# One fused cross-attention and FFN kernel: picks on another engine, a shorter chain of maxima, q copied in quarters, two residual pairs on VectorE, a new order

## The edit

- The row picks are made by VectorE, no longer by POOL. Spreading them for tiles 4 to 7 and placing the identity move to VectorE too. The memset of the warm tile, which was first on VectorE, stands behind the hidden steps and the picks. POOL sets the scan constants ahead of the row constants.
- ScalarE normalises three tiles of q instead of four, and VectorE five. q is transposed into four PSUM banks in pairs of tiles, and copied in quarters, two by each engine.
- The second part of the maxima is written straight into its rows of n01 by VectorE; the tile nd and ScalarE's copy from it are gone. POOL makes a low copy from the maxima and their first part. The parts of a move from VectorE to ScalarE (part 0) and POOL (the rest). log_d adds the maxima first and a's parts after them.
- Weighing the heads and the residual of pairs 2 and 3 are done by VectorE.
- Nineteen warm matmuls instead of fifteen run ahead of q, two more behind it. Half of centre_v stands ahead of the gates, half behind. The fillers of the middle are 8 between the second and the third group of weights and 2 behind the first x turn, where there were 4 and 5.
- All five lists are in a new order: w_round 0 and 1 ahead of the first C product, the copies of the transposed weights behind the first two magic_x, the table load of silu ahead of the squares of pairs 2 and 3, and others.

```diff
...
+X_POOL = 2
 WARM = 14
-Q_SCALAR = 4
+Q_SCALAR = 3
...
+        def wait_x1(eng, u):
+
+            if u < X_POOL:
+                eng.wait_ge(s_x1p, u + 1)
+            else:
+                eng.wait_ge(s_x1v, u + 1 - X_POOL)
...
             def max_low(_):
-                pool.wait_ge(s_nd, 1)
-                g.tensor_copy(n1[:], nd[:]).then_inc(s_n1lo, 1)
+
+                pool.wait_ge(s_mx, 1)
+                pool.wait_ge(s_n0, 1)
+                g.tensor_tensor(n1[:], mx[:], n01[0:S], ALU.add).then_inc(s_n1lo, 1)
 
             def minus_m(_):
                 pool.wait_ge(s_n1lo, 1)
-                pool.wait_ge(s_n0, 1)
-                g.tensor_tensor(res[:], n01[0:S], n1[:], ALU.add).then_inc(s_res, 1)
+                g.tensor_tensor(res[:], n01[0:S], n1[:], ALU.subtract).then_inc(s_res, 1)
                 pool.wait_ge(s_res, 1)
...
+            def a_rest(_):
+                pool.wait_ge(s_a, 1)
+                pool.wait_ge(s_p0, 1)
+                g.tensor_tensor(pd[:], av[:], p01[0:S], ALU.subtract).then_inc(s_pd, 1)
+
+            def a_part1_low(_):
+                pool.wait_ge(s_pd, 1)
+                g.tensor_copy(p1[:], pd[:]).then_inc(s_p1lo, 1)
+
+            def a_part2(_):
+                pool.wait_ge(s_p1lo, 1)
+                g.tensor_tensor(p2[:], pd[:], p1[:], ALU.subtract).then_inc(s_p2, 1)
...
-                    (row_constants, 0), (row_picks, 0), (scan_constants, 0), (clear_v, 0), (constants, 0), (pad_h, 0),
-                    (spread_gates, 0), (spread_gates, 1), (mask_k, 0), (mask_k, 1), (spread_picks, 2),
-                    (spread_picks, 3), (max_low, 0), (w_scale, 0), (minus_m, 0), (w_rows, 0), (w_rows, 1),
-                    (w_rows, 2), (w_scale, 1), (w_grid, 0), (w_grid, 1), (weigh_heads, 0), (weigh_heads, 1),
-                    (residual, 0), (residual, 1), (w_grid, 2), (w_scale, 2), (w_quant, 0), (w_quant, 1), (w_quant, 2),
-                    (weigh_heads, 2), (weigh_heads, 3), (residual, 2), (residual, 3), (x_grid, 0), (x_quant, 0),
-                    (x_grid, 1), (x_quant, 1), (x_grid, 2), (x_quant, 2), (x_grid, 3), (x_quant, 3), (h_grid, 0),
-                    (h_grid, 1), (h_quant, 0), (h_quant, 1), (h_grid, 2), (h_grid, 3), (h_quant, 2), (h_quant, 3),
-                    (h_grid, 4), (h_grid, 5), (h_quant, 4), (h_quant, 5), (h_grid, 6), (h_quant, 6),
+                    (scan_constants, 0), (row_constants, 0), (clear_v, 0), (pad_h, 0), (constants, 0),
+                    (spread_gates, 0), (spread_gates, 1), (mask_k, 0), (mask_k, 1), (w_rows, 0), (w_rows, 1),
+                    (a_rest, 0), (a_part1_low, 0), (a_part2, 0), (max_low, 0), (minus_m, 0), (w_grid, 0), (w_rows, 2),
+                    (w_scale, 0), (w_scale, 1), (weigh_heads, 0), (residual, 0), (weigh_heads, 1), (residual, 1),
+                    (w_grid, 1), (w_grid, 2), (w_quant, 0), (w_scale, 2), (w_quant, 1), (w_quant, 2), (x_grid, 0),
+                    (x_quant, 0), (x_grid, 1), (x_quant, 1), (x_grid, 2), (x_quant, 2), (x_grid, 3), (x_quant, 3),
...
+            def a_part0(_):
+
+                act.wait_ge(s_a, 1)
+                a.activation(p01[0:S], av[:], ACT.Copy).then_inc(s_p0, 1)
...
                     (spread_picks, 0), (spread_picks, 1), (ln1_log, 0), (ln1_rstd, 0), (q_norm, 0), (ln1_log, 1),
-                    (q_norm, 1), (ln1_rstd, 1), (q_norm, 2), (q_norm, 3), (place_identity, 0), (mask_k, 1),
-                    (copy_qT, 0), (abs_f, 0), (exp_f, 0), (log_f, 0), (place_v, 0), (place_v, 1), (place_v, 2),
-                    (a_part1, 0), (max_part1, 0), (place_v, 3), (exp_d, 0), (exp_d, 1), (exp_m, 0), (exp_d, 2),
-                    (square_w, 0), (square_w, 1), (copy_em, 0), (exp_d, 3), (magic_w, 0), (magic_w, 1), (exp_d, 4),
-                    (squares, 0), (square_norm, 0), (square_w, 2), (squares, 1), (square_norm, 1), (head_log, 0),
-                    (head_scale, 0), (head_log, 1), (head_scale, 1), (magic_w, 2), (exp_d, 5), (exp_d, 6), (exp_d, 7),
-                    (centre_x, 0), (centre_x, 1), (ln2_log, 0), (squares, 2), (square_norm, 2), (squares, 3),
-                    (square_norm, 3), (head_log, 2), (head_scale, 2), (centre_x, 2), (head_log, 3), (head_scale, 3),
-                    (centre_x, 3), (copy_weights, 0), (copy_weights, 1), (square_x, 0), (ln2_log, 1),
-                    (copy_weights, 2), (magic_x, 0), (square_x, 1), (ln2_rstd, 0), (ln2_rstd, 1), (magic_x, 1),
-                    (centre_x, 4), (centre_x, 5), (ln2_log, 2), (ln2_log, 3), (centre_x, 6), (centre_x, 7),
-                    (ln2_rstd, 2), (ln2_rstd, 3), (copy_xqT, 0), (silu_table, 0), (square_x, 2), (square_x, 3),
...
+                    (ln1_rstd, 1), (q_norm, 1), (q_norm, 2), (copy_qT, 0), (copy_qT, 2), (place_v, 0), (mask_k, 1),
+                    (place_v, 1), (abs_f, 0), (exp_f, 0), (log_f, 0), (place_v, 2), (a_part0, 0), (square_w, 0),
+                    (a_part1, 0), (place_v, 3), (square_w, 1), (exp_d, 0), (magic_w, 0), (exp_d, 1), (exp_m, 0),
+                    (exp_d, 2), (exp_d, 3), (copy_em, 0), (magic_w, 1), (square_w, 2), (squares, 0), (square_norm, 0),
+                    (exp_d, 4), (head_log, 0), (head_scale, 0), (squares, 1), (square_norm, 1), (head_log, 1),
+                    (head_scale, 1), (exp_d, 5), (exp_d, 6), (magic_w, 2), (exp_d, 7), (centre_x, 0), (centre_x, 1),
+                    (centre_x, 2), (centre_x, 3), (ln2_log, 0), (ln2_log, 1), (squares, 2), (square_norm, 2),
+                    (squares, 3), (square_norm, 3), (head_log, 2), (head_scale, 2), (square_x, 0), (ln2_rstd, 0),
+                    (head_log, 3), (magic_x, 0), (head_scale, 3), (ln2_rstd, 1), (square_x, 1), (magic_x, 1),
+                    (copy_weights, 0), (copy_weights, 1), (copy_weights, 2), (copy_xqT, 0), (centre_x, 4),
+                    (centre_x, 5), (ln2_log, 2), (ln2_log, 3), (ln2_rstd, 2), (centre_x, 6), (centre_x, 7),
+                    (ln2_rstd, 3), (silu_table, 0), (silu_gate, 0), (square_x, 2), (copy_xqT, 1), (magic_x, 2),
...
+            def row_picks(_):
+
+                dve.wait_ge(s_ident, 2)
+                v.tensor_tensor(pick[:], ident[:, 0:S], ident[:, S:P], ALU.add).then_inc(s_pick, 1)
+
+            def spread_picks(r):
+
+                dve.wait_ge(s_pick, 1)
+                cut = slice(2 * r * NH, 2 * (r + 1) * NH)
+                v.tensor_copy(rows[0:S, cut], pick[0:S, cut].unsqueeze(2).broadcast_to([S, 2 * NH, S])).then_inc(s_rowv, 1)
+
+            def place_identity(_):
+
+                dve.wait_ge(s_ident, 2)
+                v.tensor_copy(a2[S:P].rearrange("p (b s) -> p b s", s=S),
+                              ident[S:P, S:P].unsqueeze(1).broadcast_to([S, 2, S])).then_inc(s_a2i, 1)
...
             def max_rest(_):
+
                 dve.wait_ge(s_n0, 1)
-                v.scalar_tensor_tensor(out=nd[:], in0=mx[:], scalar=-1.0, in1=n01[0:S], op0=ALU.mult, op1=ALU.subtract
-                                       ).then_inc(s_nd, 1)
+                v.scalar_tensor_tensor(out=n01[S:P], in0=mx[:], scalar=-1.0, in1=n01[0:S], op0=ALU.mult, op1=ALU.subtract
+                                       ).then_inc(s_n1, 1)
...
+            def weigh_heads(u):
+
+                dve.wait_ge(s_att, u + 1)
+                dve.wait_ge(s_w, 16)
+                v.tensor_tensor(x1[:, 2 * u:2 * u + 2], att[:, u].rearrange("p (t h) d -> p t (h d)", t=2),
+                                wn_row.unsqueeze(1).broadcast_to([P, 2, E]), ALU.mult).then_inc(s_attv, 1)
+
+            def residual(u):
+                dve.wait_ge(s_attv, u + 1 - X_POOL)
+                v.tensor_tensor(x1[:, 2 * u:2 * u + 2], x_all[:, 2 * u:2 * u + 2], x1[:, 2 * u:2 * u + 2], ALU.add
+                                ).then_inc(s_x1v, 1)
...
-                    (clear, 0), (spread_hidden, 0), (ln1_stats, 0), (ln1_mean, 0), (ln1_stats, 1), (ln1_shift, 0),
-                    (ln1_mean, 1), (ln1_apply, 4), (ln1_apply, 5), (ln1_apply, 6), (ln1_apply, 7), (ones_v, 0),
-                    (copy_qT, 1), (mask_k, 0), (w_max, 0), (w_wide, 0), (w_max, 1), (w_max, 2), (below_zero, 0),
-                    (decay, 0), (decay, 1), (a_rows, 0), (a_part0, 0), (running_max, 0), (a_rest, 0), (max_part0, 0),
-                    (max_rest, 0), (a_part1_low, 0), (a_part2, 0), (w_inverse, 0), (w_wide, 1), (w_wide, 2),
-                    (w_inverse, 1), (w_inverse, 2), (c_product, 0), (c_product, 1), (c_product, 2), (w_round, 0),
-                    (w_round, 1), (c_product, 3), (normaliser, 0), (normaliser_done, 0), (normaliser, 1),
-                    (normaliser_done, 1), (variance, 0), (variance, 1), (scale_heads, 0), (scale_heads, 1),
-                    (w_round, 2), (c_product, 4), (c_product, 5), (ln2_stats, 0), (c_product, 6), (ln2_mean, 0),
-                    (c_product, 7), (normaliser, 2), (ln2_stats, 1), (normaliser_done, 2), (x_max, 0),
```

(112 more changed lines are left out.)

82 lines of the change are left out of this document (25 added, 57 removed).

## The computation

```python
def reference(x, ctx, gates, w_gate, w_up, w_down):       # x, ctx: 128 x 64 x 128 f32
    x = x + mlstm_attention(layernorm(x), ctx, ctx)       # 8 heads of 16
    return x + ffn(layernorm(x))

def mlstm(q, k, v, i, f):                                 # per head, S = 64
    cs = cumsum(log_sigmoid(f)); log_D = tril(cs[:, None] - cs[None, :] + i[None, :])
    m = max(log_D, -1); D = exp(log_D - m)
    C = (q @ k.T / sqrt(16)) * D
    n = maximum(abs(sum(C)), exp(-m))
    return headwise_layernorm(C / (n + 1e-6) @ v) * weight

def ffn(x):                                               # I = 352
    return fp4_linear(silu(fp4_linear(x, w_gate)) * fp4_linear(x, w_up), w_down)

def fp4_linear(x, w):                                     # both rounded to FP4 in blocks of 16
    return quant_dequant(x) @ quant_dequant(w).T
```

## The kernel as it stood

| | |
|---|---|
| time, median of 2 | 66.94 us (66.70 to 67.18) |
| profiled execution, its own time | 66.77 us |
| span of that execution, slowest core (core 7) | 65.1 us; the cores 62.4 to 65.1 us |
| mean granted TensorE clock | 0.947 on cores 3 and 7, 0.973 on core 2, 0.997 to 1.000 on the others |
| PE busy | 53.7 us (83%) |
| DVE busy | 51.7 us (79%) |
| ACT busy | 46.5 us (71%) |
| POOL busy | 44.1 us (68%) |

### Its profile

How to read it: one execution, slowest core, us unless ns; L and a number is a source line. 1 busy time by engine, 2 the same in 40 slices (tenths; PEclk the granted TensorE clock), 3 DMA queues, 4 the chain that set the end, 5 groups by cost and what they waited for, 6 DMA issues and landing times.

```text
span 65.1 us, 1965 instructions; the slowest of 8 cores (62.4 to 65.1 us)
## 1 busy us (share of the span) xinstructions
PE 53.7 (83%) x666; PEld 38.1 (59%) x666; DVE 51.7 (79%) x176; ACT 46.5 (71%) x123; POOL 44.1 (68%) x71
## 2 busy tenths in 40 slices
PE   3999949999999699977898269979996993699950
PEld 1333339898789598965552145545354772589940
DVE  1668488699699868999997495399999999999630
ACT  5495990668798998567958998558948996498700
POOL 5995369961799756999995940394594589996000
PEclk9999999999999999999559955899999999999999
DMA  0889950000000000000000000000000000002231
GB/s 0 250 124 269 256 205 0 10 0 0 0 15 0 10 0 0 15 5 0 0 0 0 0 0 0 0 0 10 0 0 0 0 0 0 5 0 81 81 112 49
DMA packets 1593, 2.44 MB, mean 37 GB/s; under 512 B 176, under 2 KB 944, under 8 KB 1584
## 3 DMA queue, kind: packets, MB, share of 16 engines
q1 hardware_dynamic: 1584, 2.32, 13.3%
HBM read 1.80 MB, written 0.52 MB: 36 GB/s over the span
## 4 chain that ended last, share of the span: by engine, by line
PE 31%; DVE 23%; ACT 13%; issue 12%; POOL 9%; DMA 6%; SPq 1%; POOLq 0%
DMA x_all<-x 6%; DVE ps_logits L865 5%; PE ps L1106 4%; DVE ps_logits L871 4%; PE ps_logits L1149 3%; POOL wy L386 3%; PE ps_logits L1021 3%; PE ps L1149 3%; PE ps L1004 3%; PE ps L991 3%; DVE hs L894 3%; POOL x L399 3%; PE ps_logits L1156 3%; PE ps L1139 2%; PE ps_logits L1086 2%
## 5 line engine op out<-in xcount | busy, mean ns | idle before, releaser
L426 POOL TENSOR_TENSOR hg<-hs,hw 128x352 bf16<-128x352 f32 x7 | 6.4, 931 | 3.3 <-DVE hs L894 3.3
L1106 PE MATMUL ps<-wT,xqT 128*128 128x352 f32 x16 | 7.2, 570 | 1.2 <-ACT xqT L592 1.2
L966 PE MATMUL ps_logits<-warm 128*128 128x512 bf16 x15 | 6.3, 613 | 1.0 <-DVE warm L675 1.0
L792 DVE SCALAR_TENSOR_TENSOR C<-ps_logits,D 128x512 f32<-128x512 f32 x8 | 5.4, 680 | 0.7 <-ACT D L532 0.5
L412 POOL TENSOR_TENSOR xg<-xs,xw 128x256 bf16<-128x256 f32 x4 | 2.9, 726 | 4.4 <-ACT xw L588 4.3
L532 ACT ACTIVATE D<-ps 128x512 f32<-128x512 f32 x8 | 4.8, 594 | 1.2 <-PE ps L1054 1.2
L1071 PE MATMUL ps<-vbd,C 128*64 128x34 f32 x128 | 4.8, 224 | 0.9 <-DVE C L792 0.9
L599 ACT ACTIVATE silu<-ps,rstd 128x352 f32<-128x352 f32 (+2 forms) x9 | 4.4, 523 | 1.6 <-PE ps L1106 1.6
L1120 PE MATMUL ps_logits<-wT,xqT 128*128 128x352 f32 x14 | 5.3, 487 | 0.1
L434 POOL TENSOR_TENSOR hq<-hg,hsz 128x352 f32<-128x352 bf16 x7 | 5.4, 785 | 0.1
L1071 PEld LDWEIGHTS ps<-vbd,C 128*64 128x64 f32 x128 | 4.3, 138 | 1.4 <-DVE C L792 1.3
(11 more groups left out here) (144 smaller groups left out, 164.0 us busy)
## 6 DMA issues: line engine op xcount, KB each, us to landing
wall_wn<-wts SPq DMA_DIRECT2D x1, 640.0 KB, 7.1
x_all<-x SPq DMA_DIRECT2D x2, 256.0 KB, 3.5
ctx_T<-ctxT SPq DMA_DIRECT2D x2, 256.0 KB, 5.3
out<-out_sb SPq DMA_DIRECT2D x3, 128.0 KB, 1.8
out<-out_sb SPq DMA_DIRECT2D x2, 64.0 KB, 1.6
pk<-pack SPq DMA_DIRECT2D x1, 90.0 KB, 4.9
```

Source lines behind the costliest of these rows:

```text
L426: g.tensor_tensor(hg[t % RING][:, cut], hs[t % RING][:, cut], hw[t % RING][:, cut], ALU.subtract).then_inc(s_hg, 1)
L792: v.scalar_tensor_tensor(out=C[t % RING][:].rearrange("p a b s -> p a (b s)"), in0=lgs[:, :, (t % 4) * 2 * S:(t % 4 + 1) * 2 * S], scalar= ...
L966: te.matmul(WARMUP[:], warm[:], warm[:].unsqueeze(1).broadcast_to([P, 4, P]), start=True, stop=True)
L1106: te.matmul(GG[t][:, 0:I], xqT[:, t, :], wT[:, 0, 0:I], start=True, stop=True).then_inc(s_gate, 1)
```

## Measured

Run time went up by 2.5%.

The kernel after takes 68.10 us (median of 11 runs, 67.81 to 68.66) against 67.14 us (median of 10, 66.11 to 67.74). The ratio is 1.0248, with a 95% interval of 1.0182 to 1.0314: slower beyond the noise, though the interval leaves open whether by more than 2%. The medians are over all runs; the ratio is over fast runs alone, without those in which the cores of one die show a lower clock and take longer, as most runs of the kernel before do. The profiled execution took 68.61 us, its slowest core spans 66.1 us.

What follows compares the result with a forecast made beforehand. Core 7 was taken as bound by dependences, no engine full. 66.9 + 2.3 - 0.3 - 1.2 - 0.8 - 1.8 - 0.2 = 64.9 us, plus some 0.6 us kept back by nearly full engines, gave 65.5 us; range 63.6 to 67.6 us.

Steps and rivals of the forecast that it cites:

- a loss of 2.3 us up to the gates' end: Front: later fillers, turning and copying q, and half of centre_v end the gates at 13.5 to 14.5 us, not 11.8.
- a shorter chain of maxima: Behind the gates: without POOL's cast and ScalarE's copy, the chain returns about 0.3 us.
- 1.2 + 0.8 + 1.8 for the middle: Middle: w_rounds in a wait 1.2 us, POOL no longer pacing 0.8 us, first xq earlier 1.8 us.
- 0.2 for the FFN: FFN: VectorE's work unchanged in amount, a gain of 0.2 us counted.
- 0.6 for full engines: From 25 to 34 us: VectorE and ScalarE, nearly full, keep back some 0.6 us of the gain.
- The late fillers: Front: the warm tile's memset ends near 3.2 us, so nineteen fillers start late and end at 9.3 us.
- the 9.3 us that the sum took: Front: end of nineteen fillers, their pitch halving after about 4 us as on core 4; 11.3 us without that.
- the other case, half pitch throughout: Front: fillers stay at 0.43 us pitch on the slowest core, losing 4 us, kernel 68.4 us; any slower outcome: chance 0.16.
- placing the rounding of the weights in a wait: Middle: two w_rounds, 1.71 us between C products, move ahead of all C products into a wait: 1.2 us back.
- POOL's lighter list: Middle: POOL spreads no picks, starts weight rows 3 us earlier and stops pacing residual 0 and the weights: 0.8 us.
- x1 of pairs 2 and 3 on VectorE: Middle: weighing and residual leave POOL; with weight copies behind the first magic, first xq comes about 1.8 us earlier.
- the expected 1.6 us: Middle: weighing and residual of pairs 2 and 3 take VectorE about 1.6 us, in its idle time.

## Looking back

### Why the prediction was wrong

The prediction said 65.5 us, faster, and the kernel takes 68.10 us against 67.14 us, slower. It counted a loss of 2.3 us up to the gates' end and a gain of 3.7 us behind it (0.3 for a shorter chain of maxima, 1.2 + 0.8 + 1.8 for the middle, 0.2 for the FFN, less 0.6 for full engines). The loss was 2.7 us; of the gain 0.5 us came.

**The main cause of the slowdown is the front: the gates end 2.7 us later on the average core and 3.7 us later on the slowest, and what the new order gives back behind them is much less.** The gates are the small matmuls that wait for q and feed VectorE's decay rows. Their mean end over the cores: 11.74 us before, 14.48 us after. The memset of the warm tile, on which TensorE's fillers (matmuls that only keep it busy) wait, had been moved behind two other VectorE steps. With VectorE setting the tile first again, the only edit, the gates end at 13.33 us and the kernel takes 66.80 us instead of 68.10 us; its cores at full clock span 64.0 us instead of 65.3 us. With the first gate matmuls' waits moved out of their loop as well the gates end at 12.50 us, the kernel takes 66.42 us and full-clock cores 63.6 us. So these two edits give back 1.7 of the 2.5 us that full-clock cores had lost (62.8 to 65.3 us). That 66.42 us lies 0.8 us below the kernel before on the same chip (67.24 us) is due to that kernel's lower clock: at full clock it is 0.9 us quicker. The last 0.76 us up to the gates' end belong to what else stands ahead of them, among it two fillers and half of centre_v (1.08 us from its first start to the gates'); that part is read from the rows and wasn't tried.

**The late fillers were foreseen, and their mechanism was right.** The prediction put the gates' end at 13.5 to 14.5 us. In the profiled execution seven cores measured 13.98 to 14.74 us, core 7 15.48 us. That core had the longest span: 14 of its 19 fillers ran at the half-clock pitch of 0.43 us, where the other cores had 6 to 10, so its fillers ended at 10.53 us instead of the 9.3 us that the sum took. The sum used one core's pace for the slowest core. The prediction named the other case, half pitch throughout, a loss of 4 us in front and 68.4 us. Its own sum gives 67.2 us with that loss, so that the measured 68.10 us lies near 68.4 us is luck. The Trainium skill (TensorE: Matmul & The Clock Gate, Part 1) gives starts 426.7 ns apart for 512 columns on the gated clock and 215.7 ns at full clock, and says that the number of slow matmuls at a kernel's start varies from run to run; the trace agrees with both: the starts are 0.427 and 0.216 us apart, and core 0 had 9 slow fillers in the changed kernel and 14 with the tile first and the waits once.

**A cost of 0.8 us in the gates was missing.** Each of the first 32 gate matmuls carried one semaphore wait before and two after, since q's halves are now copied by two engines. They took 0.87 us before and 1.50 to 1.65 us after, although both semaphores had been reached: on core 7 the last quarter of q was copied at 11.87 us, and they started at 12.85 us. With the two waits placed once ahead of them they took 0.90 us. The second wait is part of the change, and the prediction gave it no price.

**The middle was the step that failed: 1.2 + 0.8 + 1.8 us were expected from placing the rounding of the weights in a wait, from POOL's lighter list and from x1 of pairs 2 and 3 on VectorE, and with all that lies behind the gates 0.5 us stayed.** On core 0, at full clock, counted from the gates' end, the fourth C product came 1.1 us earlier (expected 0.3 + 1.2 us) and the first xq 2.3 us earlier (expected, with all the terms up to it, 4.1 us). The first h_product came only 0.8 us earlier, and the span ended 0.6 us earlier. These gains belong to pairs 0 and 1. ScalarE's list has the table load of silu behind the centring of pairs 2 and 3, and their x1 came no earlier than before (22.9 against 22.8 us behind the gates). The timeline of ScalarE on core 0 after:

```profile
38.92 0.35 ACT L577 ACTIVATE ps<-x,mv 128x128 f32<-128x128 f32 x1
39.21 0.19 ACT L566 ACTIVATE rstd<-lnv 128x2 f32<-128x2 f32 x1
39.42 1.28 ACT L648 ACT_TABLE_LOAD   x1
40.71 0.55 ACT L604 ACTIVATE silu<-ps,rstd 128x352 f32<-128x352 f32 x1
```

The first gate matmul on that core had started at 37.45 us; silu waits for the centring, the reciprocal deviations and 1.28 us of table. That x1 of pair 3 paces this stage is shown by moving pairs 2 and 3 back to POOL: x1 came 1.8 to 2.1 us later, the first h_product 1.75 to 2.05 us later, and the kernel was 2.2 us slower. The prediction added gains of successive stages as if they lay on one chain; they lay on two, and the slower one, through the heads of pairs 2 and 3 on VectorE, had gained nothing. VectorE has no idle time there in which to do the added weighing: it was busy for 4.79 of the 5.00 us from 18.0 us behind the gates in the kernel before already, and the four added instructions took 2.3 us, not the expected 1.6 us. Core 0 after, from 18.0 us behind the gates (columns: stretch, length, then busy us and count of PE, its loads, DVE, ACT, POOL, the granted clock, DMA share, GB/s):

```profile
32.50:37.50 5.00, 3.65 (x20) 1.79 (x19) 5.00 (x19) 4.43 (x18) 3.11 (x4) 1.00 0.00 0
37.50:41.30 3.80, 2.99 (x10) 1.58 (x10) 3.25 (x14) 3.77 (x11) 1.35 (x2) 1.00 0.00 0
```

VectorE is busy 5.00 of 5.00 us while the heads of pairs 2 and 3 are scaled and weighed.

**The shorter chain of maxima returned nothing, and what came back ahead of the first D is a side effect of the late gates.** The prediction gave that chain 0.3 us. From the end of VectorE's scans of the gates to the first D took 3.39 us before and 3.53 us after, on every core. D came earlier behind the gates since the two scans took 0.47 us instead of 1.38 us in the mean. VectorE, then POOL, on core 7 of the kernel before, and VectorE on core 7 after:

```profile
13.00 1.36 DVE L731 TENSOR_TENSOR_SCAN cs<-fm,lg 64x64 f32<-64x64 f32 x2 [0.41 <-ACT lg L508]
...
12.04 2.01 POOL L331 COPY rows<-pick 64x1024 bf16<-64x1024 bf16 x2
...
16.67 0.47 DVE L752 TENSOR_TENSOR_SCAN cs<-fm,lg 64x64 f32<-64x64 f32 x2 [0.41 <-ACT lg L513]
```

Before, the scans ran beside POOL's copies; in the changed kernel POOL's steps are done when the late gates let them start. With the gates moved forward again they met POOL's weight rows and took 0.96 us, and 0.34 of the 0.83 us that moving the waits had gained were gone.

**The FFN's 0.2 us of gain were 0.2 to 0.6 us of loss.** From the first h_product to the end the five full-clock cores took 23.2 to 23.6 us before, the seven after 23.8 to 23.9 us.

**The clock was left out, and it hid part of the loss.** The kernel before has cores at a lower clock in nearly every execution: those with a mean granted clock below 0.96 span 65.0 us against 62.8 us for those at 0.99 or more. Core 7 before and after, in the stretches where TensorE makes the first gates:

```profile
38.00:40.00 2.00, 1.98 (x4) 1.23 (x5) 1.41 (x7) 1.99 (x4) 0.16 (x1) 0.50 0.00 0
...
38.00:40.00 2.00, 1.85 (x7) 1.06 (x6) 1.93 (x11) 1.89 (x9) 0.44 (x1) 1.00 0.00 0
```

The first is the kernel before: the clock is at 0.50, that is 1.2 GHz, behind a TensorE gap of 1.35 us and another of 0.74 us. The second is the kernel after, at 2.4 GHz. So the change made cores at full clock 2.5 us slower (62.8 to 65.3 us in the median), and the kernel's time, which is that of the slowest core, rose by only 1.0 us in the medians, since the slowest core had about 2.2 us of lower clock to lose. What avoids the fall isn't the new placing of the middle fillers by itself: put alone into the kernel before it left 15 of 40 cores below 0.96 and took 67.83 us, against 66.75 us. It hangs on the place of x1 of pairs 2 and 3 as well: with those pairs 1.8 to 2.1 us later, on POOL, 15 of 32 cores fell below 0.96. That place alone doesn't explain it, as their x1 came as early behind the gates in the kernel before. Which gap decides is open.

### What to carry to other kernels

- Before an engine's list is reordered, look at what stands ahead of the small steps that start another engine: a memset of 0.11 us, put behind 1.5 us of copies, held TensorE for 2.2 us and cost 1.3 us of kernel time (68.10 against 66.80 us). Fillers that run ahead of work are work too, once they start late.
- A gain in one stage reaches the end only if the last input of the next stage gains as well: follow each input of the step where the chains join (here the first silu: a gate matmul, and a table load behind the last pairs), and add up each chain by itself.
- On eight cores the slowest core's clock is part of its time: read the granted clock of each core first, and compare full-clock cores with one another. Here the best variant of the new front looked 0.8 us faster than the kernel before by the median time and was 0.9 us slower at full clock.

### What the hardware showed that I had not expected

- **A second wait on every matmul cost 20 to 24 ns each**, even with its semaphore already reached: 32 small matmuls took 1.50 to 1.65 us with two waits each, 0.87 us with one each (kernel before) and 0.90 us with none.
- **POOL and VectorE hold each other up.** The same memset of vbd took 1.90 us before, when VectorE was not copying, and 2.98 us after, beside the copy of the hidden steps (1.62 to 2.91 us). The first addition of minus_m took 0.42 us before and 1.48 us after, beside VectorE's copy of the picks (from 18.74 us, 0.68 us long) and w_round (from 19.55 us, 1.18 us long); which of the two held it isn't shown. Timeline of POOL on core 0, first before, then after:

```profile
3.04 1.90 POOL L316 MEMSET vbd<- 128x2176 f32 x1
...
16.30 0.42 POOL L363 TENSOR_TENSOR res<-n 64x128 f32<-64x128 bf16 x1
...
1.78 2.98 POOL L324 MEMSET vbd<- 128x2176 f32 x1
...
18.84 1.48 POOL L361 TENSOR_TENSOR res<-n 64x128 f32<-64x128 bf16 x1
```

The Trainium skill (SBUF — State Buffer, Who interferes with whom) says that GpSimd has only the pair of SBUF interfaces that it shares with VectorE, and that of a VectorE instruction in a two-port mode and a GpSimd instruction the one that is issued first holds the pair for its whole length and blocks the other. The trace agrees for the memset: it grew by 1.08 us, and the part of the copy that ran beside it is 1.13 us long. It goes the other way too: VectorE's two scans took 0.47 us without POOL beside them. With the warm tile first and the waits moved out of their loop they took 1.21 us on core 2, beside POOL's weight rows, and ended at 14.82 us, 0.15 us behind the last of these.
